# One block instead of two in a two-stage decoder kernel, and a later split of the next context

**Profile.** One profiled execution on the slowest core, in us unless ns is written; L12 is line 12 of the kernel. 1 busy time (PEld: TensorE's weight loads), 2 busy tenths in 40 slices (PEclk: granted clock), 3 DMA queues, 4 the chain that ended last, 5 costly groups with the idle time before them and its releaser, 6 DMA issues. The chain is left out here.

```text
span 1337.0 us, 46770 instructions
## 1 busy us (share of the span) xinstructions
PE 1296.0 (97%) x18133; PEld 1079.7 (81%) x18133; DVE 1059.3 (79%) x2486; ACT 991.2 (74%) x2008; POOL 462.8 (35%) x462
## 2 busy tenths in 40 slices
PE   8899999999999999999978999999999999999995
PEld 7788888888888888888757888888888888888884
DVE  5887777787777777777746888898888888988874
ACT  6777777778777787777737787777777777777772
POOL 2222222222222222222224443535544434354431
PEclk9999999999999999999979999999999999999998
DMA  9300000000000000000000011100011111000110
GB/s 245 88 3 1 0 0 0 0 0 0 0 0 0 0 0 0 0 0 0 2 2 26 27 34 33 33 27 18 22 33 33 33 33 33 26 14 26 33 35 16
DMA packets 41825, 29.39 MB, mean 22 GB/s; under 512 B 3195, under 2 KB 36923, under 8 KB 41787
## 3 DMA queue, kind: packets, MB, share of 16 engines
q1 hardware_dynamic: 41627, 28.82, 7.8%
q10 hardware_dynamic: 160, 0.03, 0.0%
HBM read 17.83 MB, written 11.01 MB: 22 GB/s over the span
## 5 line engine op out<-in xcount | busy, mean ns | idle before, releaser
L730 POOL TENSOR_TENSOR a_fq<-a_e_q,a_r_q 128x512 f32<-128x512 f32 x128 | 164.8, 1287 | 465.5 <-ACT a_e_q L606 465.5
L1042 POOL TENSOR_TENSOR b_pm<-b_e,b_rsum 128x1024 f32<-128x1024 f32 x64 | 122.5, 1915 | 354.6 <-DVE b_rsum L1526 354.6
L768 DVE TENSOR_TENSOR a_am<-PS,causal 128x512 f32<-128x512 f32 x256 | 164.3, 684 | 29.0 <-PE PS L422 29.0
L603 ACT ACTIVATE a_r_q<-PS 128x512 f32<-128x512 f32 x128 | 76.7, 599 | 146.8 <-PE PS L350 146.8
L786 DVE TENSOR_TENSOR a_ot_lo<-PS,a_ot_hi 128x512 fp32r<-128x512 f32 x128 | 88.5, 691 | 92.2 <-ACT a_ot_hi L625 92.2
L430 PEld LDWEIGHTS PS<-a_v,a_am 64*64 64x64 f32 x6144 | 119.0, 134 | 48.6 <-issue 48.6
L430 PE MATMUL PS<-a_v,a_am 64*64 64x65 f32 x6144 | 142.9, 222 | 7.1 <-DVE a_on L781 2.9
L1504 DVE TENSOR_TENSOR b_g_lo<-PS,b_g_hi 128x308 fp32r<-128x308 f32 x256 | 110.8, 472 | 43.3 <-ACT b_g_hi L1330 43.3
L422 PE MATMUL PS<-a_fq,a_fk 64*64 64x128 f32 (+1 forms) x4096 | 109.7, 244 | 1.1 <-issue 1.1
L1369 ACT ACTIVATE b_e<-PS 128x308 f32<-128x308 f32 x256 | 107.1, 433 | 4.3 <-PE PS L1073 2.6
L1330 ACT ACTIVATE b_g_hi<-PS 128x308 fp32r<-128x308 f32 x256 | 103.9, 434 | 6.5 <-PE PS L1073 4.7
(11 more groups left out here) (213 smaller groups left out, 3734.2 us busy)
## 6 DMA issues: line engine op xcount, KB each, us to landing
vo_there<-rawv SPq DMA_DIRECT2D x64, 104.0 KB
b_vo<-vo_there SPq DMA_DIRECT2D x32, 208.0 KB
CX<-in_ctx SPq DMA_DIRECT2D x1, 2464.0 KB
out_x<-X SPq DMA_DIRECT2D x16, 128.0 KB, 1.9
out_x<-X SPq DMA_DIRECT2D x32, 64.0 KB, 2.1
X<-in_x SPq DMA_DIRECT2D x2, 768.0 KB, 13.3
rawv<-in_L_attn_Wq SPq DMA_DIRECT2D x1, 512.0 KB, 3.6
rawo<-in_L_attn_Wk SPq DMA_DIRECT2D x1, 512.0 KB, 4.9
```

Source lines behind the costliest of these rows:

```text
L730: pool.tensor_tensor(fq[:, p % 2], e_q[:], r_q[:], ALU.add).then_inc(fq_done, 1)
L768: dve.tensor_tensor(am[:, p % 2, j].rearrange("k (c e) s -> k c e s", e=2), PS[:, B_A + j, :].rearrange("k (c e s) -> k c e s", e=2, s=S), ...
L1042: pool.tensor_tensor(pm[:, q % 2].rearrange("s p i b c -> s (p i) b c"), keys, factor.broadcast_to([128, 2 * QH, 2, KM]), ALU.mult).then_i ...
```

**Timings so far.**

| what | value |
|---|---|
| median of 3 runs | 1339.14 us (1338.81 to 1340.45) |
| the profiled execution: time, span | 1338.7 us, 1337.0 us |
| busy share of the span: PE, DVE, ACT, POOL | 97%, 79%, 74%, 35% |
| PE's share of the chain of work that ended last | 43%, and 3% "issue" |
| last matmuls of the first stage start at, first of the second stage at | 687.42 us, 689.74 us |
| PE's idle time before that first matmul, by the timeline | 1.21 us, ended by the block's start |

**Computes.**

```python
x = x + _L0_attn_ref(_layernorm(x), Wq, Wk, Wv, Wo, proj)      # causal linear attention, 16 heads of 64
x = x + _L0_xattn_ref(_layernorm(x), ctx_1024, ..., Wq, Wkv, Wo, bo)
x = x + _L0_ffn_ref(_layernorm(x), weight)                     # einsum with sign(weight)

def _L0_xattn_ref(latents, context, ln_l_w, ln_l_b, ln_c_w, ln_c_b, Wq, Wkv, Wo, bo):
    lat = layernorm(latents, ln_l_w, ln_l_b)
    ctx = layernorm(context, ln_c_w, ln_c_b)
    q, (k, v) = heads(lat @ Wq), heads(split(ctx @ Wkv))
    attn = softmax(clip(einsum('bhnd,bhsd->bhns', q, k) * scale, -11.0, 11.0))
    return einsum('bhns,bhsd->bhnd', attn, v).reshape(b, n, INNER) @ Wo + bo
```

**Patch.** The two `nc.Block()` of the stages become one, in which every engine runs its list of the first stage and then that of the second, with no meeting of all engines between them. The semaphores of both stages are held to the end of the kernel instead of being given back. In the second stage's third quarter, ACT's `ct_hi_step` moves from before the first two exponentials to after the copies of the transposed probabilities, and DVE's `ct_lo_step` from before `exp_sums` to after it. Re-indented lines are left out here.

```diff
             def asem(name):
-                return pa.enter_context(nc.semaphore(name))
+                return sem(name)
...
-            with nc.Block() as block:
-
-                @block.sync
-                def _(sp):
+            def a_sync(sp):
...
-                @block.tensor
-                def _(pe):
+            def a_tensor(pe):
...
                                 g_ev_part((q + 1) % NQ, QH * (u + 1), (0, 1))
-                            if q == 2 and not last:
-                                ct_hi_step(g + 2)
                             if not (first and q < 2):
                                 act.wait_ge(p_ready, 3 * (u - 1))
                             exp_part(q, u, (0, 1))
...
                             if previous:
                                 pt_inner_ev(u - 1)
+                            if q == 2 and not last:
+                                ct_hi_step(g + 2)
                             if q == 1 and not first:
                                 acc_ev_step(g)
...
                             if more:
                                 g_lo_part((q + 1) % NQ, QH * (u + 1), (2, 3))
+                            exp_sums(u, q)
                             if q == 2 and not last:
                                 ct_lo_step(g + 2, m_use(g, first, last, "ct"))
-                            exp_sums(u, q)
...
+            with nc.Block() as block:
+                @block.sync
+                def _(sp):
+                    a_sync(sp)
+                    b_sync(sp)
+
+                @block.tensor
+                def _(pe):
+                    a_tensor(pe)
+                    b_tensor(pe)
...
```

More of the change, by code:

```diff
@@ new lines, in group @@
+                            v_half(p - GB, 0, xtn_hi, xtn_lo, use(g, first, last, f"v{p}"))
+                        if not (first and p < 2):
+                            ot_transposes((p - 2) % NP, u - 2, first and p == 2)
+                        if two:
+                            k_step((p + 2) % NP, u + 2, hi, lo)
+                        if p == P_XT and not last:
+                            xt_transposes(g + 1, use(g, first, last, "xt"))
+                        if p == P_FIN and not first:
+                            fin_transposes(use(g, first, last, "fin"), g)
@@ new lines, in group @@
+                        if first and p == 1:
+                            ffn_transpose()
+                        if p == 0:
+                            pe.wait_ge(misc_free, use(g, first, last, "v0"))
+                        if p == GB:
+                            pe.wait_ge(misc_free, use(g, first, last, "v3") + 1)
+                        tiles(p, u, True, one, first and p == 0)
+                pe.wait_ge(consts, 2)
+                for _ in range(N_WARM):
+                    pe.transpose(PS[:, 7, 0:128], ident, ident)
@@ new lines, in a_tensor @@
+                w_transposes(0)
+                w_transposes(1)
+                with_proj(0)
+                w_transposes(2)
+                w_transposes(3)
+                xt_transposes(0, None)
+                with_proj(1)
+                with_proj(2)
+                pe.wait_ge(misc_free, 1)
+                pe.wait_ge(p_lo, 1)
+                q_step(0, 0, xtn_hi, xtn_lo, True)
+                w_transposes(4)
+                pe.wait_ge(s_lo, 1)
+                v_half(0, 0, xtn_hi, xtn_lo, None)
@@ new lines, in a_tensor @@
+                v_half(1, 0, xtn_hi, xtn_lo, None)
+                pe.wait_ge(p_lo, 2)
+                k_step(0, 0, xtn_hi, xtn_lo)
+                with_proj(3)
+                w_transposes(5)
+                v_half(2, 0, xtn_hi, xtn_lo, None)
+                pe.wait_ge(misc_free, 2)
+                v_half(3, 0, xtn_hi, xtn_lo, None)
+                q_step(1, 1, xtn_hi, xtn_lo)
+                w_transposes(6)
+                w_transposes(7)
+                k_step(1, 1, xtn_hi, xtn_lo)
@@ new lines, in a_tensor @@
+                m_product(0)
+                m_product(1)
+                pe.wait_ge(exchanged_set, 1)
+                tiles(NP - 1, -1, False, True)
+                group(0, True, False)
+                with pe.Fori(1, NG - 1) as g:
+                    group(g, False, False)
+                group(NG - 1, False, True)
+                wo_step(NP - 3, U - 3)
+                ot_transposes(NP - 2, U - 2)
+                wo_step(NP - 2, U - 2)
+                ot_transposes(NP - 1, U - 1)
@@ new lines, in a_tensor, with a_scalar, copy_transposed, high_part @@
+                wo_step(NP - 1, U - 1)
+                fin_transposes(use(NG - 1, False, True, "end"), NG)
+            def a_scalar(act):
+                def copy_transposed(n):
+                    i, c, bank = T_JOBS[n]
+                    act.wait_ge(t_mm, n + 1)
+                    act.activation(wt[i][:, c * 512:(c + 1) * 512], PS[:, bank, :], ACT.Copy).then_inc(t_cp, 1)
+                def high_part(n):
+                    act.wait_ge(p_mm, n + 1)
+                    act.activation(dests[n][0], PS[:, P_BANKS[n], :], ACT.Copy).then_inc(p_hi, 1)
+                def ffn_copy():
+                    act.wait_ge(t_mm, len(T_JOBS) + 1)
+                    act.activation(ffn_t[:], PS[:, B_OT, 0:D], ACT.Copy).then_inc(t_cp, 1)
+                def exp_q_step(i, begin=False):
+                    act.wait_ge(q_proj, i + 1)
+                    if not begin:
+                        act.wait_ge(fq_done, i)
+                    act.activation(r_q[:], PS[:, B_QK, :], ACT.Relu)
+                    act.activation(e_q[:], PS[:, B_QK, :], ACT.Relu, scale=-1.0).then_inc(nq_done, 1)
+                    act.wait_ge(nq_done, i + 1)
+                    act.activation(e_q[:], e_q[:], ACT.Exp, scale=-1.0).then_inc(eq_done, 1)
+                def exp_k_step(i, begin=False):
+                    act.wait_ge(k_proj, i + 1)
+                    if not begin:
+                        act.wait_ge(fk_done, i)
+                    act.activation(r_k[:], PS[:, B_QK, :], ACT.Relu)
+                    act.activation(e_k[:], PS[:, B_QK, :], ACT.Exp).then_inc(ek_done, 1)
+                def v_evac(b, half, n, bank=B_MISC):
+                    act.wait_ge(v_mm, n)
+                    act.activation(v[:, b, half * NP:(half + 1) * NP, 0:HD],
+                                   PS[:, bank, :].rearrange("s (h d) -> s h d", d=HD),
+                                   ACT.Copy).then_inc(misc_free, 1)
+                def ot_hi_step(i, begin=False):
+                    act.wait_ge(ot_done, i + 1)
+                    if not begin:
+                        act.wait_ge(wo_done, i)
+                    act.activation(ot_hi[:], PS[:, B_OT, :], ACT.Copy).then_inc(othi_done, 1)
+                def xt_hi_evac(n):
+                    act.wait_ge(xt_done, n)
+                    act.activation(xtn_hi[:], PS[:, B_MISC, :], ACT.Copy).then_inc(xthi_done, 1)
+                def copy_over(part):
+                    dst, src = ((xt_hi, xtn_hi), (xt_lo, xtn_lo))[part]
+                    act.activation(dst[:], src[:].bitcast(F32), ACT.Copy).then_inc(cur_ready, 1)
+                def acc_to_sbuf(n):
+                    act.wait_ge(wo_done, NP * n)
+                    act.activation(acc_sb[:], PS[:, B_ACC, :], ACT.Copy).then_inc(acc_evac, 1)
+                def v_turn(g, p, first, last):
+                    if p < GB:
+                        if not first:
+                            act.wait_ge(av_done, NP * g)
+                        v_evac(p, 1, NP * g + p + GB + 1)
+                    elif not last:
+                        act.wait_ge(av_done, NP * g + NP // 2)
+                        v_evac(p - GB, 0, NP * g + p + GB + 1)
+                def group(g, first, last):
+                    for p in range(NP):
+                        u = NP * g + p
+                        two = not (last and p >= NP - 2)
+                        if two:
+                            exp_q_step(u + 2)
+                        v_turn(g, p, first, last)
+                        if not (first and p < 2):
+                            ot_hi_step(u - 2, first and p == 2)
+                        if two:
+                            exp_k_step(u + 2)
+                        if p in (0, 2):
+                            copy_over(p // 2)
+                        if p == 2 and not first:
+                            acc_to_sbuf(g)
+                        if p == P_XT and not last:
+                            xt_hi_evac(g + 2)
+                        if first and p < 2:
+                            high_part(6 + p)
+                        if first and p == 1:
+                            high_split(act, split_a[1:2])
+                            ffn_copy()
+                        if first and p in (5, 6):
+                            high_split(act, split_b[p - 5:p - 4])
+                act.dma_start(projbd[0:HD, 0:HD], proj).then_inc(w_in["proj"], 16)
+                act.dma_start(projbd[HD:128, HD:128], proj).then_inc(w_in["proj"], 16)
```

(284 more changed lines are left out.)

1625 lines of the change are left out of this document (633 added, 992 removed).

**Estimate beforehand.** The prediction took PE as the bound of the second stage. A loss of 26 us (1.85 us in each of 14 groups), less 1.5 us saved once at the border, led to 1362 us, range 1344 to 1368 us.

**Effect.** Run time went up by 2.3%.

The changed kernel took 1370.9 us (median of 4 runs, 1367.11 to 1375.03), and the kernel before 1339.8 us beside it (4 runs, 1338.81 to 1342.53). The ratio is 1.0229 with a 95% interval of 1.0195 to 1.0264: 31 us slower. The profiled execution of the changed kernel took 1375.03 us, with a span of 1373.1 us and a mean granted clock of TensorE (PE) of 0.982; before, the span was 1337.0 us and that clock 0.991. PE's busy share fell from 97% to 95%.

A forecast was written before the change was run, and what follows sets the result against it.

The forecast's parts named there:

- PE as the bound of the second stage: Second stage: PE's list of waits is almost empty, so a wait gained there adds to the end and one lost comes off.
- The first wait: Third quarter: PE's value product, needing the bank the first split operation reads, comes at about 768.35 us, 0.65 us later than before.
- The hold by POOL: Third quarter: DVE's second split operation is held to the end of POOL's division, 769.96 us; PE waits another 1.2 us.
- the case without it: Second stage without POOL's hold: the loss is 0.65 us in each of 14 groups, 9 us, and about 1347 us in all.
- 1.85 us in each group: Second stage: the later DVE split delays PE by 0.65 and 1.2 us in each of 14 groups, 26 us in all.
- The border of the stages: Between the stages: without the meeting, PE gets back 1.21 us of idle time and some queue time, about 1.5 us, once.
- The gain of 0.3 us in each group: Third quarter: ACT's later split removes PE's wait for the exponential, 0.16 us in the rows, perhaps 0.3 us with pipeline refill.

**Why the prediction was wrong.**

The forecast was 1362 us, in a range of 1344 to 1368 us, against a measured 1370.9 us (1339.8 before). The terms of its sum give 1363.6 us (1339.1 + 26 - 1.5); it does not say where the other 1.6 us went.

**The main cause.** In the third quarter of each of the second stage's groups, VectorE (DVE) splits the next context with two operations. Moved behind the sums, they make TensorE (PE) wait twice in 13 of the 15 groups that have the split (once in one, not at all in the first), and behind the two waits PE's clock often falls to half for some 3 us. With DVE's split alone put back ahead of the sums the kernel took 1339.3 us; with both moves and two blocks as before, 1378.0 us. The larger part comes from the second operation, which GpSimd (POOL) holds up: with POOL's division made to wait until that operation was done, the changed kernel took 1344.9 us, 26 us less.

**PE as the bound of the second stage.** The prediction said that a wait that PE gains there is added to the end. It was: the two waits total 23.8 us in the changed kernel, 1.8 us in a group, and the groups without half clock come every 40.0 instead of 38.3 us.

**The first wait.** PE's value product needs the bank that the first split operation reads. The prediction put this product 0.65 us behind its old start, with 0.3 us already deducted for an earlier wait of PE, for the exponential, that would go; so it put the wait near 0.95 us. PE waited 0.76 us. The mechanism held, and the size was a little large.

**The hold by POOL.** The prediction read from a DVE operation of 4 columns, which took 1.06 us beside a POOL operation of 1.05 us, that the second split operation would be held to the end of POOL's division. It was: 1862 instead of 380 ns. PE waited 1.01 us for it, against 1.2 us forecast. With the division made to wait until that operation was done, it took 0.38 us again and the kernel 1344.9 us, which isolates the hold; the prediction had about 1347 us for the case without it. The Trainium skill states the rule in "SBUF — State Buffer", section "SBUF: two separate sides": a POOL instruction and a DVE operation that needs the pair of ports the two engines share (one in a mode of two ports, or with two inputs in SBUF) do not run side by side; the one that starts first has the pair for its whole length, and the other waits. The trace agrees: the held operation ended 0.18 us after POOL's. The low output split, which has one of its two inputs in PSUM, was not held: two of these operations, for most of their time beside the delayed division, took 1.28 us, 640 ns each against a mean of 677 ns in the changed kernel.

**The step that failed: 1.85 us in each group was taken as the whole price of the later DVE split.** The direct price was even less, 40.0 - 38.3 = 1.7 us. But the prediction counted only the length of the waits and left out what PE's clock does behind them. In 7 of the 14 intervals from one split to the next the granted clock fell to half for some 3 us, and such an interval is 1.5 us longer at equal waits: 10.5 us. With 1.7 us for each of the 13 intervals that have waits, 22 us, that is the 31.5 us by which the changed kernel was slower between the first and the last split, less about 1 us that the first interval was shorter. Without the 10.5 us the changed kernel would have taken some 1360 us, an estimate from these numbers that lies inside the forecast. When the second wait was taken out, and 0.75 us in each group stayed, no window from 720 to 1300 us was below full clock. So the first wait alone does not bring it. That it takes both, 1.8 us in a stretch of 2.7 us, is likely but not shown, as the second wait without the first was not tested. At the start of the second stage the changed kernel has a longer single wait, and its granted clock stayed at 1.00 from there to 720 us:

```profile
696.76 0.41 PE L1062 MATMUL PS<-b_ctn_hi,m_hi 128*128 128x308 f32 x1 [1.34 <-DVE b_ctn_lo L1480]
```

Why the half clock comes in only half of the groups was not tested. The Trainium skill ("TensorE: Matmul & The Clock Gate", Part 1, "What's actually happening") says that the gate follows PE's recent activity on a phase of its own, not tied to the kernel's instructions; no run here shows that phase.

**The border of the stages: 1.5 us was forecast, 5.2 us came.** The prediction gave the missing meeting of all engines PE's idle time before the second stage, 1.21 us, and some queue time. With the one block alone, and both splits in their old places, the first product of `vo_step` came 5.2 us earlier at an equal start. Of these, 1.4 us are the earlier first transposes of the second stage, about as forecast. The rest goes with the clock again: before, the windows from 690 to 700 us had 0.50, and with one block 0.96. In the whole time the one block alone gave 3.2 us (1335.8 us against 1339.0), since it took some 1.5 us more behind the last split, where its clock was at half from 1309 to 1312 us and that of the kernel before was not.

**The gain of 0.3 us in each group from the later split of ScalarE (ACT) was a small loss.** The prediction took it as a gain, lost again only in the wait for the bank. With one block and only ACT's split moved the kernel took 1339.3 us, against 1335.8 us with neither split moved, and its groups came every 38.5 instead of 38.3 us: PE's wait for the exponential, 2.2 us in all, was replaced by 6.6 us of waits for the low part of the output, 0.45 us in each group. DVE starts the low output split 1.45 us behind PE's value product there (809.94 and 808.49 us), and 0.90 us behind it in the kernel before (768.60 and 767.70 us).

**What the prediction could not know.** The profiled execution of the changed kernel lost 6.2 us in the first 60 us, where PE stopped for 3.6 us with nothing to wait for. The kernel with the one block alone has the same first stage and had no such stop in its trace. So that stop is not put down to the change; it may be part of why the changed kernel's runs lie 8 us apart. In the profiled execution it nearly cancels with the 5.9 us that the border gave there, which was luck.

**What to carry to other kernels.**

Before an operation is moved behind others on an engine that has time to spare, look for who waits for its result and for its bank, and for what will then run beside it: here a DVE operation on SBUF alone met POOL's division and took five times as long. Where the bound engine is PE, a new wait has two prices, its length and the half clock that may follow: here 0.75 us in each group had no half clock behind it, and 0.76 us followed by 1.01 us often had. When a change bundles several edits, time each alone: here one gave 3 us, one cost some 3 us, and one cost over 30.

**What the runs showed of the hardware that was not expected.**

PE can stop in the middle of a row of independent products with no wait that the profile shows, while DMA is busy (timeline of PE, changed kernel; "issue" is time without a visible wait):

```profile
28.36 0.51 PE L420 MATMUL PS<-a_fq,a_fk 64*64 64x128 f32 x15
32.49 0.60 PE L420 MATMUL PS<-a_fq,a_fk 64*64 64x64 f32 x17 [3.62 <-issue]
```

and, in the kernel with one block and only ACT's split late, at the same product:

```profile
28.96 0.51 PE L420 MATMUL PS<-a_fq,a_fk 64*64 64x128 f32 x15
33.37 1.00 PE L420 MATMUL PS<-a_fq,a_fk 64*64 64x64 f32 x17 [3.90 <-issue]
```

The windows from 30 to 40 us then show a granted clock of 0.69 and 0.63. In the trace of the one block alone the longest such stop between 20 and 60 us is 0.9 us, and that window has 1.00. It is PE's first pass through this code, and the DMA engines are full until some 34 us; but they are as full in the kernel before, whose trace has no stop at this product. The stop stands in two of the six traces. That late instructions are its cause is a guess that was not tested.

The half clock follows idle time of PE far shorter than those stops: in the changed kernel, waits of 0.76 and 1.01 us, with the value product between them, were enough in half of the groups.
